# Running the experts of a mixture layer on rows sorted by expert instead of on every row

## The edit

The experts stage is replaced by four parts. Routing, over 16 batches: projection (the four partial sums are now added by TensorE, as 32 products of 256 columns in place of 8 and three additions), norm, choice of two experts, then the rank of each row within its expert, by products with a 0/1 triangle and a matrix of ones. Each normalized row, with its name as a 257th element, is written to a table `xs` in HBM at the place of its rank, by eight indirect transfers of 128 rows per batch from GpSimd's queue. In the second part VectorE counts the rows of each expert and lists which expert owns each of 136 blocks of 128 rows, and where its rows lie; padding rows fill the last block of each expert. In the third part every block is loaded, transposed, multiplied by the two weights of its expert, whose number each engine reads into a register, and stored by an indirect transfer to a table `ys` by the rows' names. In the fourth part the two results of each row are loaded, scaled and added. Weights are loaded behind the second batch's inputs. The tile `o_s` has two buffers.

The new lines, cut to the core (all old lines of the experts stage are removed):

```diff
 KCHUNKS = -(-KEYS // P)
+SPAN = BATCH * QUERIES + P
+SLOT_ROWS = EXPERTS * SPAN + EXPERTS * P
...
+def experts_program(nc, x, g_attn, g_ffn, wo, bo, o_parts, router_w, w_in, b_in, w_out, b_out, ident_in, xs, ys, out):
+    AHEAD = 4
+    TURN = 8
+    NK = 2
...
+        logit_ps = ps[:, 4, 0:TILES * EXPERTS]
+        rank_ps = ps[:, 5, 0:TILES * EXPERTS]
+        total_ps = ps[:, 5, TILES * EXPERTS:(TILES + 1) * EXPERTS]
+        xt_ps, hid_ps, ht_ps, y_ps = (ps[:, 2 * n:2 * n + 2, 0:DIM] for n in range(4))
...
+        o_s = sb("o", [P, 2, HALVES, 4, QUERIES])
+        x2 = sb("x2", [P, BATCH, TILES, DIM])
...
+        rows = sb("rows", [P, 2, NK, TILES, DIM + 1])
...
+        place_i = sb("place_i", [P, 2, TILES, NK], I32)
...
+        spare = o_s[:].rearrange("p u a s q -> p (u a s q)")
+        xt_s, pre, hid, ht_s, y_s = (spare[:, n * AHEAD * DIM:(n + 1) * AHEAD * DIM].rearrange("p (a d) -> p a d", a=AHEAD) for n in range(5))
+        xb = spare[:, 5 * AHEAD * DIM:5 * AHEAD * DIM + AHEAD * (DIM + 1)].rearrange("p (a d) -> p a d", a=AHEAD)
+        name_of = sb("name_of", [P, TURN], I32)
...
+        def routing(stages):
+            for s in range(BATCH + len(stages) - 1):
+                for lag, stage in reversed(list(enumerate(stages))):
+                    if stage is not None and 0 <= s - lag < BATCH:
+                        stage(s - lag)
+        def block_steps(engine, step, lag):
+            PEEL = 2
+            for j in range(PEEL * TURN):
+                step(j, j % TURN, j // TURN)
+            with engine.Fori(PEEL, BLOCKS // TURN) as g:
+                for u in range(TURN):
+                    step(g * TURN + u, u, g)
+            for j in range(BLOCKS, BLOCKS + lag):
+                step(j, j % TURN, j // TURN)
+        def has(j, lag):
+            return not isinstance(j, int) or 0 <= j - lag < BLOCKS
...
+                sp.dma_start(g_s[:, n:n + 1], g.rearrange("(o n) -> o n", o=1).broadcast_to([P, 1])).then_inc(first_loads, 16)
+            for b in range(BATCH):
+                u = b % 2
+                if b >= 2:
+                    sp.wait_ge(projected, b - 1)
+                    sp.wait_ge(x2_done, b - 1)
+                sp.dma_start(x2[:, b], x[b].rearrange("(t p) d -> p t d", p=P)).then_inc(x_loaded[u], 16)
                 for s in range(4):
+                    sp.dma_start(o_s[:, u, :, s], o_parts[s, bass.ds(b * DIM, DIM)].rearrange("(a p) n -> p a n", p=P)).then_inc(o_loaded[u], 16)
+                if b == 1:
+                    sp.dma_start(win_s[:], w_in.rearrange("e (a p) n -> p e a n", p=P)).then_inc(weights, 16)
+                    sp.dma_start(wout_s[:], w_out.rearrange("e (a p) n -> p e a n", p=P)).then_inc(weights, 16)
+                    sp.dma_start(bin_s[:], b_in.rearrange("(o e) n -> o e n", o=1).broadcast_to([P, EXPERTS, HIDDEN])).then_inc(weights, 16)
+                    sp.dma_start(bout_s[:], b_out.rearrange("(o e) n -> o e n", o=1).broadcast_to([P, EXPERTS, DIM])).then_inc(weights, 16)
+                    sp.wait_ge(pads_made, 2)
+                    sp.dma_start(xs[bass.ds(EXPERTS * SPAN, EXPERTS * P)].rearrange("(e p) d -> p e d", p=P), pads[:]).then_inc(spare_stored, 16)
+            sp.wait_ge(listed, 2)
+            sp.wait_ge(spare_stored, 16)
...
+            def load(j, u, g):
+                if not isinstance(j, int) or j >= AHEAD:
+                    sp.wait_ge(xt_done, j - AHEAD + 1)
+                at = sp.value_load(row_i[0:1, bass.ds(j, 1)], min_val=0, max_val=SLOT_ROWS - P)
+                sp.dma_start(xb[:, u % AHEAD], xs[bass.ds(at, P)]).then_inc(xb_loaded[u % AHEAD], 16)
+            block_steps(sp, load, 0)
+            for u in range(TURN):
+                sp.wait_ge(y_stored[u], 16 * BLOCKS // TURN)
+            def fetch(b):
+                for k in range(NK):
+                    sp.dma_start(yy(b % 2)[:, k], ys[bass.ds(k * BATCH * QUERIES + b * QUERIES, QUERIES)].rearrange("(t p) d -> p t d", p=P)).then_inc(yy_loaded[b % 2], 16)
+            for b in range(2):
+                fetch(b)
+            for b in range(BATCH):
+                sp.wait_ge(finished, TILES * (b + 1))
+                sp.dma_start(out[b].rearrange("(t p) d -> p t d", p=P), res(b % 2)).then_inc(stored[b % 2], 16)
+                if b + 2 < BATCH:
+                    fetch(b + 2)
+            for u in range(2):
+                sp.wait_ge(stored[u], 16 * BATCH // 2)
...
+            for b in range(BATCH):
+                u = b % 2
+                pool.wait_ge(placed, b + 1)
+                pool.wait_ge(copied, b + 1)
+                for t in range(TILES):
+                    for k in range(NK):
+                        G.indirect_dma_start(xs, bass.IndirectOffsetOnAxis(ap=place_i[:, u, t, k:k + 1], axis=0), rows[:, u, k, t], None).then_inc(scattered[u], 16)
+            pool.wait_ge(pads_placed, 1)
+            pool.wait_ge(pads_named, 1)
+            for e in range(EXPERTS):
+                G.indirect_dma_start(xs, bass.IndirectOffsetOnAxis(ap=pad_place_i[:, e:e + 1], axis=0), pads[:, e], None).then_inc(pads_stored, 16)
+            def store(j, u, g):
+                pool.wait_ge(y_done, j + 1)
+                pool.sem_inc(passed, 1)
+                G.indirect_dma_start(ys, bass.IndirectOffsetOnAxis(ap=name_of[:, u:u + 1], axis=0), y_s[:, u % AHEAD], None).then_inc(y_stored[u], 16)
+            block_steps(pool, store, 0)
...
+            def project(b):
+                u = b % 2
+                pe.wait_ge(o_loaded[u], 64 * (b // 2 + 1))
+                pe.wait_ge(x2_done, b)
+                for t in range(TILES):
+                    for s in range(4):
+                        for a in range(HALVES):
+                            mm = nc.tensor.matmul(o_ps[:, t * DIM:(t + 1) * DIM], o_s[:, u, a, s, t * P:(t + 1) * P], wo_s[:, a],
+                                                  start=s == 0 and a == 0, stop=s == 3 and a == HALVES - 1, skip_group_check=True)
+                mm.then_inc(projected, 1)
+            def route(b):
+                pe.wait_ge(normed, b + 1)
+                pe.wait_ge(xnt_done, b)
+                for a in range(HALVES):
                     for t in range(TILES):
+                        mm = nc.tensor.transpose(turn_ps[:, a, t * P:(t + 1) * P], rows[:, b % 2, 0, t, a * P:(a + 1) * P], ident[:])
+                mm.then_inc(turned, 1)
+                pe.wait_ge(xnt_done, b + 1)
+                pe.wait_ge(best_done, b)
+                for t in range(TILES):
                     for a in range(HALVES):
...
+            def rank(b):
+                pe.wait_ge(picked, b + 1)
+                pe.wait_ge(placed, b)
+                nc.tensor.matmul(rank_ps, later[:], pick[:].rearrange("p t e -> p (t e)"), start=True, stop=False)
+                nc.tensor.matmul(rank_ps, ones[:], earlier[:, 0:TILES].rearrange("p t e -> p (t e)"), start=False, stop=True).then_inc(ranked, 1)
+            routing([project, None, route, rank, None])
+            pe.wait_ge(placed, BATCH)
+            nc.tensor.matmul(total_ps, ones[:], earlier[:, TILES], start=True, stop=True).then_inc(counted, 1)
+            pe.wait_ge(weights, 16 * 4)
+            pe.wait_ge(listed, 2)
+            def step(j, u, g):
+                if has(j, 4):
+                    i, v = j - 4, u % AHEAD
+                    e = pe.value_load(owner_i[0:1, bass.ds(i, 1)], min_val=0, max_val=EXPERTS - 1)
+                    pe.wait_ge(ht_done, i + 1)
+                    if not isinstance(i, int) or i >= 2:
+                        pe.wait_ge(y_done, i - 1)
+                    for a in range(HALVES):
+                        mm = nc.tensor.matmul(y_ps[:, u % 2], ht_s[:, v, a * P:(a + 1) * P], wout_s[:, bass.ds(e, 1), a].rearrange("p o n -> p (o n)"), start=a == 0, stop=a == HALVES - 1)
                     mm.then_inc(y_made, 1)
+                if has(j, 3):
+                    i, v = j - 3, (u - 3) % AHEAD
+                    pe.wait_ge(hid_done, i + 1)
+                    if not isinstance(i, int) or i >= 2:
+                        pe.wait_ge(ht_done, i - 1)
+                    for a in range(HALVES):
+                        mm = nc.tensor.transpose(ht_ps[:, (u - 3) % 2, a * P:(a + 1) * P], hid[:, v, a * P:(a + 1) * P], ident[:])
+                    mm.then_inc(h_turned, 1)
+                if has(j, 1):
+                    i, v = j - 1, (u - 1) % AHEAD
+                    e = pe.value_load(owner_i[0:1, bass.ds(i, 1)], min_val=0, max_val=EXPERTS - 1)
+                    pe.wait_ge(xt_done, i + 1)
+                    if not isinstance(i, int) or i >= 2:
+                        pe.wait_ge(pre_done, i - 1)
+                    for a in range(HALVES):
+                        mm = nc.tensor.matmul(hid_ps[:, (u - 1) % 2], xt_s[:, v, a * P:(a + 1) * P], win_s[:, bass.ds(e, 1), a].rearrange("p o n -> p (o n)"), start=a == 0, stop=a == HALVES - 1)
+                    mm.then_inc(hid_made, 1)
+                if has(j, 0):
```

(213 more changed lines are left out.)

260 lines of the change are left out of this document (96 added, 164 removed).

## The computation

```python
x = x + tanh(g_xattn) * attention(layernorm(x), ctx, ...)     # (16, 512, 256)
x = x + tanh(g_ffn) * moe(layernorm(x), ...)

def moe(x2):                                     # T = 8192 rows of D = 256
    probs = softmax(x2 @ router_w)               # E = 8 experts
    top_p, top_e = top_k(probs, 2)               # K = 2 of 8 for each row
    order = argsort(top_e.reshape(-1))           # rows sorted by expert
    se, sp, st = flat_e[order], flat_p[order], tok[order]
    xd = x2[st]                                  # N = 16384 rows
    h = sum over e of where(se == e, gelu(xd @ w_in[e] + b_in[e]), 0)     # H = 256
    y = sum over e of where(se == e, h @ w_out[e] + b_out[e], 0)
    return zeros(T, D).at[st].add(y * sp[:, None])
```

## Where the time went without the edit

| | |
|---|---|
| time, median of 3 runs | 7370.05 us (7369.19 to 7371.92) |
| the profiled execution's own time | 7368.65 us |
| its span in the trace | 7367.0 us |
| granted TensorE clock, mean over the span | 0.745 of full speed |
| busy: TensorE | 5603.0 us (76%) |
| busy: VectorE | 6060.0 us (82%) |
| busy: ScalarE | 5713.1 us (78%) |
| busy: GpSimd | 2234.2 us (30%) |
| chain of waits that ended last | TensorE 14%, VectorE 1%, all others 0% |

### Profiler output for the unedited kernel

How to read it: one execution, slowest core, us unless ns; L and a number is a source line. 1 busy time by engine, 2 the same in 40 slices (tenths; PEclk the granted TensorE clock), 3 DMA queues, 4 the chain that set the end, 5 groups by cost and what they waited for, 6 DMA issues and landing times. The chain is left out here.

```text
span 7367.0 us, 165552 instructions
## 1 busy us (share of the span) xinstructions
PE 5603.0 (76%) x20864; PEld 1908.2 (26%) x20864; DVE 6060.0 (82%) x49979; ACT 5713.1 (78%) x12708; POOL 2234.2 (30%) x10037
## 2 busy tenths in 40 slices
PE   8976767767777777767777777677777775999999
PEld 5541111111111111111111111111111111666666
DVE  5559999999999999999999999999999995444443
ACT  2328999998999999989999999899999995222222
POOL 2223333333333333333333333333333332000000
PEclk9986776666677666666666766666676766999999
DMA  6651111111111111111111111111111112111110
GB/s 206 224 197 31 31 30 30 33 30 30 33 32 31 30 32 30 30 30 30 30 30 33 30 33 33 27 33 32 32 33 32 31 33 62 49 37 51 49 37 23
DMA packets 315562, 343.78 MB, mean 47 GB/s; under 512 B 113912, under 2 KB 238464, under 8 KB 314240
## 3 DMA queue, kind: packets, MB, share of 16 engines
q1 hardware_dynamic: 311936, 324.40, 15.7%
q0 software_dynamic: 2304, 8.39, 0.3%
HBM read 212.38 MB, written 120.10 MB: 45 GB/s over the span
## 5 line engine op out<-in xcount | busy, mean ns | idle before, releaser
L868 DVE MAX8 a_cand<-a_scores 128x8 f32<-128x42 f32 (+1 forms) x38912 | 4383.9, 195 | 295.3 <-issue 267.1
L591 PE MATMUL a_ring<-a_q,a_k 99*128 99x512 bf16 (+1 forms) x3328 | 1474.3, 555 | 800.5 <-ACT a_scores L656 513.8
L621 ACT ACTIVATE a_junk_act<-a_cand,a_ntau 128x304 f32<-128x304 f32 (+1 forms) x3840 | 1932.1, 519 | 150.2 <-DVE a_ntau L730 64.8
L536 PE MATMUL a_out<-a_attn,a_v 128*16 128x512 f32 (+1 forms) x6656 | 1428.5, 802 | 492.1 <-ACT a_attn L660 492.0
L656 ACT COPY a_scores<-a_ring 128x1024 f32<-128x1024 f32 (+1 forms) x2048 | 1609.0, 828 | 203.6 <-DVEq L822 104.4
L660 ACT ACTIVATE a_attn<-a_ring 128x1024 f32<-128x1024 f32 (+1 forms) x1792 | 1653.3, 975 | 1.9 <-PE a_ring L591 1.6
L587 PE MATMUL a_ring<-a_k,a_q 96*128 96x512 bf16 (+1 forms) x4096 | 1343.0, 455 | 90.9 <-DVE a_ident L681 32.9
L621 ACT ACTIVATION_READ_ACCUMULATOR a_junk_act<-a_cand,a_ntau 128x1 f32 x3840 | 785.2, 204 | 0.0
L587 PEld LDWEIGHTS a_ring<-a_k,a_q 96*128 96x128 bf16 x4096 | 384.7, 117 | 1473.0 <-ACT a_attn L660 690.7
L591 PEld LDWEIGHTS a_ring<-a_q,a_k 99*128 99x128 bf16 (+1 forms) x3328 | 287.3, 119 | 1635.9 <-ACT a_scores L656 893.5
L1206 ACT ACTIVATE e_hid<-e_hid_ps,e_b_in 128x512 f32<-128x512 f32 x256 | 173.1, 687 | 669.5 <-PE e_hid_ps L1153 669.2
(11 more groups left out here) (173 smaller groups left out, 5939.8 us busy)
## 6 DMA issues: line engine op xcount, KB each, us to landing
a_k<-k_parts SPq DMA_DIRECT2D x1536, 50.0 KB
k_parts<-p_ks SPq DMA_DIRECT2D x48, 800.5 KB, 7.4
o_parts<-a_o SPq DMA_DIRECT2D x1024, 32.0 KB, 1.6
e_o<-o_parts SPq DMA_DIRECT2D x64, 512.0 KB, 6.5
p_ctx<-in_ctx_t SPq DMA_DIRECT2D x16, 1601.0 KB, 8.5
v_heads<-p_v SPq DMA_DIRECT2D x16, 1536.0 KB
a_q<-q_parts SPq DMA_DIRECT2D x1536, 16.0 KB
a_v<-v_heads SPq DMA_DIRECT2D x256, 96.0 KB
```

The costliest lines, as they stand in the source:

```text
L536: mm = nc.tensor.matmul(out_ps[at:at + HEAD_DIM], v_st[0:rows, u, c], attn[0:rows, k, (c % 2) * BANK:(c % 2 + 1) * BANK], start=c < 4, sto ...
L591: mm = nc.tensor.matmul(at[0:rows, m * BANK:(m + 1) * BANK], k_st[0:SCORE_ROWS + TAU_ROWS, ut, c * P:c * P + rows], q_st[0:SCORE_ROWS + TA ...
L621: ins = nc.scalar.activation(into[:, t].rearrange("p (a b) -> p a b", b=CHUNKS), cand[:, u % SLOTS, t, 0:w], ACT.Relu, bias=ntau[:, u % 2, ...
L868: ins = V.max(cand[:, u % SLOTS, t, :, c], scores[:, u % SLOTS, t, lo:hi])
```

## On the chip

New time over old: 0.955, so faster.

The changed kernel takes 7037.59 us (median of 4 runs, 7034.51 to 7042.48); the kernel before takes 7369.62 us beside it. The ratio is 0.955, with a 95% interval of 0.9534 to 0.9567: 332 us faster. The forecast was a gain of 45 us, and its range began at 7180 us.

The account below looks back on a forecast made before the run. TensorE was taken to bound the experts stage. Routing 440, listing 20, blocks 530, filling and draining 15 and combining 110 make 1115 us, less 20 at the start, 1095 against 1138; likeliest 7325 us, range 7180 to 7500.

Parts of the forecast that it names:

- That TensorE bound the stage before: Experts stage before: TensorE 95 of 100 us busy at clock 0.95, 1138 us in all, 71 us a batch.
- the change cuts that work: Experts stage: three quarters of the expert products leave TensorE's path, but four parts are strung one after another.
- two of its terms: Blocks, forecast at 530 us plus 15 us for filling, draining and last stores, and routing, forecast at 440 us.
- A block at 3.9 us: Block part: 3.9 us a block, 530 us for 136, with 2.5 us of it TensorE's products and transpositions.
- 0.49 us a product: Block part: a product of 256 columns costs TensorE 500.1/1024 = 0.49 us, two records each.
- register reads, waits and a lowered clock: Block part: register reads and waits between VectorE's passes, and gaps that lower the clock, bring a block to 3.9 us.
- VectorE's three passes: Block part: three VectorE passes of about 0.4 us a block, with register reads and waits between.
- Routing at 25 us a batch and 440 us in all: Routing part: about 25 us a batch for 16 batches, 440 us with the filling of the pipeline.
- The price of a scatter: Routing: each of eight scatters a batch estimated at 1.3 us, up from 0.77 us for the plain store.
- the wait for them: Routing: norm of batch b waits until the eight scatters of batch b - 2, started in the same step, have landed.
- Listing, combining, start: Listing the blocks and padding 20 us; combining 110 us; start about 20 us saved because the weights come later.
- 6.9 us a batch for combining: Combining part: 6.9 us a batch, 110 us in all.

## Afterwards

### Why the prediction was wrong

**The main cause of the outcome.** The kernel gains because the experts' products fall from the equivalent of 2048 products of 256 columns (8 experts on 64 tiles of 128 rows, 4 each) to 544 (136 blocks, 4 each). Half of the 2048 are the experts' first products, which ran 512 columns wide before (6240 to 7367 us; two records for each):

```profile
L1153 PE MATMUL e_hid_ps<-e_xnt,e_w_in 128*128 128x512 f32 x1024 | 463.4, 595 | 0.0
```

With each block's products issued four times, so that there were 2176 of them and all else was the changed kernel's, it took 7677 us, 308 us more than the kernel before. So sorting, scattering and combining by themselves cost time, and the smaller number of products pays for them. From twice to four times the products a product cost 0.42 to 0.43 us. At 0.43 us the cut is worth 1504 x 0.43 = 647 us. What is given back shows in the trace: 384 more products in the projection, about 165 us at the same price; 96 us of combining and 27 us of listing, in which TensorE stands still; 58 us for reading the expert's number in every block (with both engines' reads left out the kernel took 6979 us); about 60 us for the blocks' 544 transpositions at 0.11 us. The start is 19 us shorter, as the weights no longer come first and the three additions of 1.2 us that stood ahead of the first product are gone. These terms sum to a gain of about 260 us of the 332. Part of the rest is the price of a product: before, the 2048 showed as busy for 463.4 + 500.1 = 963.5 us, 0.47 us each, and by that price the same sum comes to about 343 us. Smaller terms, as the bias products and gate transpositions that went away (31.8 and 9.6 us busy before) and the rank products that came (12 us busy), were not followed one by one.

**That TensorE bound the stage before, and that the change cuts that work: right.** The direction was right too, but by luck as much as by the sum: the forecast gain of 43 us is far smaller than the errors of two of its terms, 182 and 100 us, which both happened to make the forecast too slow. What failed were the size of a block and, in routing, an overlap.

**A block at 3.9 us: wrong, 2.63 us.** The prediction sized TensorE's part at 2.5 us, with 0.49 us a product from the busy time of the experts' second products, and came to 3.9 us by register reads, waits and a lowered clock, 1.4 us for which it gave no row. With expert 0's weights and biases for every block, so that no engine read a number, a block took 2.17 us; four products at 0.43 and four transpositions at 0.11 us are 2.15 (two transpositions took 0.21 us to the start of what followed). The reads were a true cost, but 0.43 us a block (58 us in all when both engines' reads were taken out, 51 us when only TensorE's were). The clock did not fall: the granted clock was 1.00 from 6650 to 6850 us, within the block part, and still 1.00 when half of the products were left out and TensorE was busy only 75%. VectorE's three passes ran beside TensorE's work: from 6650 to 6850 us VectorE was busy 95 of 200 us and TensorE 196.

**Routing at 25 us a batch and 440 us in all: wrong, 340 us.** The price of a scatter was right (1.3 us estimated, 1.26 us from one to the next), and so was the wait for them, which stands on VectorE with 7 us a batch. What failed is the overlap: 25 us is about what the projection (14 to 16 us) and eight scatters (10.4 us) make one after the other, and they run side by side. In the batch that was followed through, eight scatters and their landing take 12 us from the place numbers on, and the projection of a later batch, 15.75 us, is going on all the while. VectorE was ready 1.08 us before TensorE. Five batches, from the projection that begins at 6406.97 us to that at 6505.35, take 19.7 us each. The two loops lie close together. Six of the 16 projections took 15.75 us, at a granted clock of 0.89; five took 14.05 or 14.06 us, at 1.00. Behind four of these five it was TensorE that waited, 0.18 to 0.70 us, for VectorE's rows, as here:

```profile
6402.97 1.09 PE L1233 MATMUL e_ps<-e_ident,e_rows 128*128 128x128 f32 x8 [0.18 <-DVE e_rows L1390]
```

With the partial sums back on VectorE and only 8 products in the projection, the scatter loop set the batch at 22.4 us, TensorE idled 8.6 us of each, and the kernel took 7068.7 us, 31 us more. Without its three additions of 1.2 us that loop would be about 18.7 us, an estimate, and so 1 us under the batch of the changed kernel. In that run the clock was low, 0.62 from 6300 to 6500 us, and TensorE's part of the loop was longer (the eight transpositions took 1.97 us and not 1.07).

The indirect stores of the blocks land 2.4 us after issue (median). The Trainium skill, in "DMA: Bandwidth & Descriptors", section "Anatomy of one DMA — SWDGE (gpsimd) path", puts about 2 us of fixed cost on each such transfer, most of it the confirmation that the last byte has landed. The trace agrees with the size. Eight scatters in a row pay the landing once: they start 1.26 us apart, and VectorE goes on 2.76 us after the start of the last.

**Listing, combining, start: near in size** (20, 110 and 20 us forecast; 27, 96 and 19 measured). The forecast's 6.9 us a batch for combining stood there without working, so that it came near shows nothing of its mechanism. Combining is bound by loads: in its 96 us VectorE is busy 54, and the chain of waits, 53% of it loads and 29% VectorE's passes, goes from load to load:

```profile
6958.28 7.38 DMA e_o<-ys
6966.09 1.28 DVE e_x L1493 x3
6967.39 1.69 DVE e_o L1498 x4
6970.07 6.70 DMA e_o<-ys
```

**What stays open.** Whether the 0.37 us a block on TensorE's queue is the read itself or the setting up of addresses that depend on it was not separated; leaving out the read took both away. With each block's products issued twice, and all reads in place, a block took 3.89 us, what a block without reads (2.17 us) and four more products at 0.43 us make. So nothing of the reads was left there, which speaks for time of the queue, running beside the products, and against time of the array. No run left the scatters out of routing, so how far their loop lies under TensorE's rests on the waits and the estimate above.

### What to carry to other kernels

Before a wait is added to a sum, look at what runs during it: a wait of 7 us cost nothing in the batch followed here, because the product stream that has to end anyway was longer by 1 us. A TensorE that shows as 97% busy is not proof that it sets the time, since the ends of its products are modelled; leave work out or add some and see whether the time follows (leaving out half of the blocks' products saved 33 us, where 272 products at 0.43 us would have been 117). And work that is cut to about a quarter on the engine that bounds a stage gives much of it back in the seams, so count the stretches in which that engine stands still.

### What the runs showed of the hardware

- Two register reads a block on TensorE's queue, with the addresses that hang on them, cost 51 us over 136 blocks (0.37 us a block) where a block has four products. With eight products a block nothing of them showed (3.89 us a block, against 2.17 us without reads and four products at 0.43 us). With two products a block TensorE idled 0.30 us ahead of each.
- A float32 product of 256 columns with 128 stationary columns takes 0.42 to 0.43 us at a granted clock of 1.00 when nothing else holds it (8 products more a block cost 3.39 us), though the records of two of them show 1.03 us.
- An indirect transfer of 128 rows of about 1 KB takes 0.96 us of GpSimd's time and one goes out every 1.26 us, against 0.77 us of its time for a plain store of 512 rows in the kernel before.
